# Attention kernel with a squared-ReLU feed-forward on eight cores: ScalarE's rounding of the second norm moved from the middle to the end of its step

## The diff under test

In each of the 35 steps of the loop ScalarE's program has the same instructions as before. In the steps that have a rounding, it comes last, behind both evictions of transposes and the eviction of the product with the values, and no longer between the exponential and them. The rounding of the eighth tile, behind the loop, stays where it is.

```diff
                     e.activation(out=Pb[n % 3][:, 0:w], in_=negS[n % 2][:, 0:w], func=AF.Exp,
                                  bias=col(76 + n % 2), scale=-1.0, accum_out=col(78 + n % 2)).then_inc(s_wp)
-                tt, seg = side(a, 5)
-                if seg == 0:
-                    rounded(tt)
                 if 0 <= a - 2 < NW and len(wgroups(a - 2)) == 3:
                     probabilities_out(a - 2, 2)
                 st, g0 = side_groups(a)
                 if st is not None:
                     transposed(st, g0, 7)
...
                            in_=pv(2560, 128, p0, p0 + 64)).then_inc(s_wov)
                 if st is not None:
                     transposed(st, g0 + 1, 7)
+                tt, seg = side(a, 5)
+                if seg == 0:
+                    rounded(tt)
             e.wait_ge(s_wp, NW)
```

## What the kernel has to compute

```python
h = layernorm(x)
q_sem, k_sem, q_geo, k_geo, v = (split(h @ W) for W in (...))      # q_geo, k_geo with rope
k_sem2, k_geo2, v2 = pool(k_sem), pool(k_geo), pool(v)             # 48 block means + 1024 local keys
scores = (q_sem @ k_sem2.T + q_geo @ k_geo2.T) / sqrt(32) * exp(logit_scale)
probs = softmax(where(k_pos <= pos, scores, -1e9))
x = x + concat_heads(probs @ v2) @ Wo

h = layernorm(x)                                                   # the second norm
routing = top_k(h @ gate_w, 2).values
y = square(relu(h @ up_w)) @ down_w + (h @ expert_weight) * routing.sum(-1)
x = x + layernorm(y) * ln_gamma + ln_beta
```

## Baseline

| what | value |
|---|---|
| time before | 1543.24 us (1541.71 at the lowest) |
| the profiled execution | 1541.2 us, span of its slowest core 1539.3 us |
| TensorE (PE) busy | 1351.5 us, 88% of the span |
| VectorE (DVE), ScalarE (ACT), GpSimd (POOL) busy | 554.8, 365.0, 225.5 us |
| the rounding (L1083) | 8 instructions, 1882 ns each at the median, the first at 314.2 us and the last at 507.3 us |
| mean granted clock of TensorE on this core | 0.947 of full speed |

### Its profile

One profiled execution on the slowest core, in us unless ns is written; L12 is line 12 of the kernel. 1 busy time (PEld: TensorE's weight loads), 2 busy tenths in 40 slices (PEclk: granted clock), 3 DMA queues, 4 the chain that ended last, 5 costly groups with the idle time before them and its releaser, 6 DMA issues.

```text
span 1539.3 us, 21213 instructions; the slowest of 8 cores (1527.8 to 1539.3 us)
## 1 busy us (share of the span) xinstructions
PE 1351.5 (88%) x7883; PEld 652.0 (42%) x7883; DVE 554.8 (36%) x887; ACT 365.0 (24%) x654; POOL 225.5 (15%) x193
## 2 busy tenths in 40 slices
PE   2267895688887999999999999999999999999993
PEld 1134473244444444444444444444444444444441
DVE  5647704687553100014123023123032132032187
ACT  4547523455555311110100100100100100100132
POOL 1022402043322300000000000000000000000067
PEclk9999977698786999999999999999999999999997
DMA  9978305821200894750840930921912913801167
GB/s 236 268 199 252 114 2 144 137 110 68 98 29 29 141 166 64 123 96 1 136 84 1 155 64 7 169 44 25 167 28 40 156 24 57 149 14 28 26 218 234
DMA packets 45522, 157.89 MB, mean 103 GB/s; under 512 B 5360, under 2 KB 16240, under 8 KB 38000
## 3 DMA queue, kind: packets, MB, share of 16 engines
q0 software_dynamic: 31696, 86.72, 35.3%
q1 hardware_dynamic: 13728, 69.83, 13.4%
HBM read 226.48 MB, written 16.78 MB: 158 GB/s over the span
## 4 chain that ended last, share of the span: by engine, by line
PE 76%; DMA 10%; issue 5%; DVE 4%; ACT 4%; POOL 0%; DVEq 0%; POOLq 0%; ACTq 0%; SPq 0%
PE PSA L842 27%; PE PSA L827 25%; PE PSA L569 5%; PE PSA L593 5%; PE PSA L525 4%; DMA arena<-wu 4%; DMA arena<-xb 3%; DMA arena<-we 2%; DMA arena<-wq 2%; PE PSA L518 1%; PE PSA L650 1%; PE PSA L558 1%; PE PSA L745 1%; PE PSA L747 1%; PE PSA L586 1%
## 5 line engine op out<-in xcount | busy, mean ns | idle before, releaser
L842 PE MATMUL PSA<-arena 128*128 128x512 bf16 x2048 | 445.0, 379 | 6.1 <-DVE arena L1024 4.8
L827 PE MATMUL PSA<-arena 128*128 128x512 bf16 x2048 | 443.9, 379 | 2.2 <-ACT arena L1109 1.1
L842 PEld LDWEIGHTS PSA<-arena 128*128 128x128 bf16 x2048 | 200.1, 98 | 249.7 <-issue 10.9
L827 PEld LDWEIGHTS PSA<-arena 128*128 128x128 bf16 x2048 | 200.1, 98 | 244.8 <-issue 4.4
L1035 DVE TENSOR_TENSOR arena<-PSA,arena 128x512 f32<-128x512 f32 x256 | 176.7, 690 | 231.4 <-PE PSA L842 231.3
L1248 ACT ACTIVATE arena<-PSA 128x1024 bf16<-128x1024 f32 x64 | 65.5, 1024 | 771.8 <-PE PSA L827 771.8
L1024 DVE TENSOR_TENSOR arena<-arena 128x1024 bf16<-128x1024 bf16 x64 | 44.3, 692 | 501.2 <-ACT arena L1248 501.2
L593 PE MATMUL PSA<-arena 128*128 128x512 bf16 x384 | 104.2, 400 | 17.8 <-DMA arena<-wq 14.7
L569 PE MATMUL PSA<-arena 128*128 128x512 bf16 x512 | 111.6, 380 | 1.6 <-DMA arena<-we 1.6
L494 POOL DMA_DIRECT2D arena<-wu x59 | 31.3, 530 | 431.5 <-PE PSA L827 431.5
L855 DVE BATCH_NORM_STATS2 stat<-arena 128x6 f32<-128x512 f32 x128 | 78.9, 679 | 28.7 <-DMA arena<-xb 28.7
(11 more groups left out here) (129 smaller groups left out, 984.3 us busy)
## 6 DMA issues: line engine op xcount, KB each, us to landing
arena<-xb SPq DMA_DIRECT2D x40, 1024.0 KB, 11.4
arena<-wu POOLq DMA_DIRECT2D x64, 512.0 KB, 13.9
arena<-wd POOLq DMA_DIRECT2D x8, 4096.0 KB, 30.6
arena<-we POOLq DMA_DIRECT2D x4, 2048.0 KB, 25.7
x1sp<-arena SPq DMA_DIRECT2D x8, 1024.0 KB, 3.9
arena<-x1sp SPq DMA_DIRECT2D x8, 1024.0 KB, 7.8
out<-arena SPq DMA_DIRECT2D x14, 512.0 KB, 3.8
arena<-wq POOLq DMA_DIRECT2D x8, 512.0 KB, 15.2
```

Source lines behind the costliest of these rows:

```text
L827: op = e.matmul(pv(512 * pb, 512), wub[m % NWU][:, k, :], xn2Tv[:, k, 512 * seg:512 * (seg + 1)], start=(k == 0), stop=(k == KD - 1))
L842: op = e.matmul(pv(512 * (4 + c), 512), hv[:, k, 128 * tt:128 * (tt + 1)], wdb[g % 2][:, k, 512 * c:512 * (c + 1)], start=(k == 0), stop=( ...
```

## Measured

Change in run time: -0.94%.

The changed kernel takes 1528.70 us at the median (1527.19 to 1529.70, 4 runs) beside 1543.24 us (1541.71 to 1544.56, 3 runs) for the kernel before. The ratio is 0.9906, with a 95% interval of 0.9894 to 0.9919: 0.9% faster, about 14.5 us. Executions over 1.5% above the fastest of the same kernel, which show a lower granted clock on the cores of one die, are left out of all times and ratios here (of the kernel before, one of 4, at 1767.36 us, and 6 of the 10 taken beside the experiments; of the first experiment's kernel 2 of 4, at 1570.43 and 1720.06 us). The profiled execution took 1528.53 us, with a span of 1527.0 us on its slowest core (core 7; before it was core 5, with 1539.3 us).

The account below looks back on a forecast made before the run. TensorE paces the loop, held once per rounding step by ScalarE's rounding ahead of group 6's eviction; 1543.2 - 9.6 (waits) + 1.5 (new place) - 2 (clock) = about 1533 us, between 1523 and 1542 us.

Parts of the forecast that it names:

- The gain per step: Six loop steps (tt = 1 to 6): TensorE's wait ahead of group 7 shrinks, about 6 x 1.6 = 9.6 us.
- The 1.5 us that the new place was to cost: Short steps (tt = 1 to 3): next exponential may start up to 0.5 us later, 1.5 us in all given back.
- The clock: Projections behind TensorE's pauses: shorter pauses may save one or two at the low clock, 2 us more gained.
- The slower end: Next step: moved rounding holds TensorE as long, low clock spreads, about 1548 us; chance 0.02 for slower by over 2%.
- the later start of GpSimd's subtraction: Behind the moved rounding: the subtraction starts later, but its result is wanted only three steps on; no cost counted.

Follow-up runs that it names:

- the first experiment: Kernel before, with the rounding at its old place cut from 2048 to 16 columns for the loop's seven tiles: 1529.21 and 1531.16 us, ratio 0.9884.

## Afterwards

### Why the prediction was right, and two of its terms mis-sized

The forecast was 1533 us and the measurement 1528.7 us, inside the range of 1523 to 1542 us. The way was right; the gain was forecast at 10 us and is 14.5 us.

**The main cause.** ScalarE's rounding of 1.88 us stood ahead of the eviction of a group of transposes, for which TensorE waits before it may write the next group into the same PSUM bank. Taking it out of that path removed 9.2 us of waits of TensorE (12.0 us in the loop before, 2.8 us after); most of the other gain is its clock, by which its busy time fell by 4.7 us. With the order unchanged and the rounding cut from 2048 to 16 columns, the kernel gained as much (ratio 0.9884, interval 0.9856 to 0.9913, against 0.9906 for the change), so it is the length of the rounding ahead of the eviction, and not another effect of the order. With the rounding right behind that eviction, and the other two evictions of the step left behind it, the ratio is 0.9893 (0.9874 to 0.9913): this one eviction is what mattered.

**The gain per step was forecast rightly.** The forecast took six steps at about 1.6 us each, 9.6 us, less than the rounding's own length, since one or two evictions and the product with the values stay between the two groups. In the six steps the idle time of TensorE ahead of the second group of transposes fell from 10.6 to 1.6 us in sum, by 9.0 us. In the step that rounds tile 4 the distance from the end of one group to the start of the next went from 2.75 to 0.95 us, the 1.8 us that were forecast; in the step that rounds tile 6 an idle time of 1.54 us went to nothing.

**The 1.5 us that the new place was to cost are about 0.5 us, and in other steps.** The forecast let the next exponential start up to 0.5 us late in the short steps, those of tiles 1 to 3. It does start late: behind the roundings of tiles 1 and 2 by 0.54 and 0.59 us, and behind those of tiles 3 to 5 by 0.19 us each. But behind tiles 1 and 2 TensorE's transposes wait no longer for it (0.31 us with the whole rounding there, and 0.31 us with 16 columns of it), and only in the longer steps behind tiles 3 to 5 is the lateness passed on, about 0.2 us each. TensorE's idle time ahead of these transposes is 1.83 us in the six steps, and 1.28 us with the rounding at the new place cut to 16 columns. The times of the two kernels (ratios 0.9906 and 0.9898, the second with an interval of 0.9862 to 0.9935) are too close to tell this cost.

**The clock was mis-sized: 2 us forecast, 4.7 us net measured.** The forecast gave the clock one or two projections of eight products. Of the loop's 28 projections eight took more than 3 us before, and five in the changed kernel (medians over the cores). The traces show that TensorE, which is granted either 1.2 or 2.4 GHz in the loop, was at the lower level in the work behind several pauses: a projection took 3.62 us behind the pause of tile 4, and 1.89 us in the changed kernel in the same place. The six steps behind the pauses fell from 52.9 to 47.0 us in sum, and TensorE's busy time, with the same 7883 products, fell by 4.7 us (1351.5 to 1346.8). That this follows from the pause, and not from the order of ScalarE, was tested: with ScalarE's order as before and eight products that nobody reads, 1.47 us in the step of tile 4, in each of the six pauses, the six steps stayed long (39.9 us in sum, 41.1 before), while those behind fell to 45.8 us and the kernel ran at 0.9939 of its time (0.9919 to 0.9958). The Trainium skill says, on its page "TensorE: Matmul & The Clock Gate", section "A second HAM failure mode: psum-queue depth-cycling", that in a kernel that cycles through banks of PSUM, TensorE's frequent short idle times between groups of products made the clock swing between half and full rate, and that throughput was lost to these changes. The trace agrees, though here one bank is waited for: with pauses of at most 2.3 us, 12.0 us in all, TensorE was at the low clock for 66.5 us of the loop, and with products in them for 40.6 us. The pauses are not all of it, since 47.2 us at the low clock are left in the changed kernel; what brings those was not tested.

Not all of the clock's gain was kept. The last steps of the loop now run at the low clock, where before the very last were at the high one: the low clock lasted for 16.0 us behind the last scores instead of 5.9 us, nine products with the values took 1.13 us in the last step instead of 0.74 us, and from the last scores to the expert product it is 23.1 us instead of 20.4 us. So 10.4 and 5.9 us were gained in the loop and 2.7 us lost in its drain. What decides at which clock the last steps run was not tested: they have little side work in either kernel.

**The slower end did not come.** It was that the rounding would hold TensorE as long at its new place and that the low clock would spread. It holds it for about 0.5 us in sum, and the low clock takes 47.2 us of the loop instead of 66.5 us.

**The sum.** In the forecast's terms the runs show 9.0 us from the waits, 0.5 us back and 4.7 us from the clock, 13.2 us in all, beside 13.4 us measured from the first scores to the first expert product; the last 1.1 of the 14.5 us lie outside that stretch and within the 2.5 us by which the changed kernel's own runs differ. The forecast is not right by luck: both mis-sized terms erred the same way and did not cancel.

### What to carry to other kernels

In an engine's program, what another engine waits for goes ahead of long work that is wanted only a step later: here moving 1.88 us behind an eviction of 0.58 us was enough. Right behind that eviction the long work did not delay the next step's exponential; at the end of the step it made it up to 0.59 us late, though no difference in the kernel's time was clear of the noise. When a pause of TensorE is priced, look at the products behind it as well: if they run at twice their shortest duration, the pause costs more than its own length, and a version of the kernel that keeps the pause but gives TensorE work in it that nobody reads tells the two parts apart. Look also at the end of the stretch, since a gain of the clock in one place can be lost again in the next.

### What was not expected of the hardware

With pauses of TensorE of at most 2.3 us, in steps of 5.6 to 8.0 us, the steps behind ran in part at the low clock, and 48 products that nobody reads, eight in each pause (1.47 us in the step of tile 4), took much of that away: a kernel with more work for TensorE was 0.6% faster (ratio 0.9939). The mean granted clock between 290 and 500 us went from 0.82 in the kernel before to 0.85 in that kernel and in the changed one, on the slowest core of each.

The forecast took the later start of GpSimd's subtraction as free. For VectorE it was not. Its short scaling of a 128x128 matrix (L1008, 0.25 us at the median) took 3.49 us in the changed kernel when it met this subtraction, and ended 0.04 us after it:

```profile
406.98 4.07 POOL L468 TENSOR_TENSOR arena<-arena 128x2048 bf16<-128x2048 f32 x1 [3.38 <-ACT arena L1083]
...
407.60 3.49 DVE L1008 TENSOR_SCALAR arena<-identb,stat 128x128 bf16<-128x128 bf16 x1 [0.18 <-DVE stat L1004]
```

VectorE's busy time rose by 12.4 us over the kernel (554.8 to 567.2 us). TensorE hardly felt it: its wait for VectorE's work ahead of the projections went from 0.7 to 0.9 us. Why VectorE is held there was not tested.
